# New stage orders on four engines for a fused graph-attention, graph-convolution and LSTM kernel

**Trace summary.** How to read it: one execution, slowest core, us unless ns; L and a number is a source line. 1 busy time by engine, 2 the same in 40 slices (tenths; PEclk the granted TensorE clock), 3 DMA queues, 4 the chain that set the end, 5 groups by cost and what they waited for, 6 DMA issues and landing times. The chain is left out here.

```text
span 362.6 us, 9487 instructions; the slowest of 8 cores (361.1 to 362.6 us)
## 1 busy us (share of the span) xinstructions
PE 345.6 (95%) x2813; PEld 291.6 (80%) x2813; DVE 294.4 (81%) x1417; ACT 304.3 (84%) x762; POOL 232.3 (64%) x368
## 2 busy tenths in 40 slices
PE   8998899999999999999999999999999998999994
PEld 3765698898998998989999899888764447679994
DVE  6779899899999998999999999987675436447766
ACT  2778799899999999999999999996779955578774
POOL 7347898988889787898888987789610003700232
PEclk9999999999999999999999999999999999999997
DMA  3369665353563634637436354300007000000001
GB/s 94 80 159 219 186 166 136 79 127 89 118 157 100 155 88 118 156 87 167 108 99 163 96 125 103 73 2 4 1 2 231 0 0 2 0 3 1 0 2 58
DMA packets 19300, 32.22 MB, mean 89 GB/s; under 512 B 4017, under 2 KB 5426, under 8 KB 19122
## 3 DMA queue, kind: packets, MB, share of 16 engines
q1 hardware_dynamic: 19106, 31.43, 35.2%
q10 hardware_dynamic: 144, 0.20, 0.2%
HBM read 11.43 MB, written 0.52 MB: 33 GB/s over the span
## 5 line engine op out<-in xcount | busy, mean ns | idle before, releaser
L1484 ACT ACTIVATE work_a<-work_a 128x128 f32<-128x128 f32 x256 | 82.2, 409 | 0.9 <-DVE work_a L1649 0.8
L1649 DVE CUSTOM_DVE_ANT_0 work_a<-bank,mask 128x128 f32<-128x128 f32 x256 | 58.9, 286 | 0.6 <-issue 0.4
L1258 PE MATMUL bank<-w_l,work_a 128*128 128x128 f32 x384 | 52.2, 279 | 0.7 <-ACT work_a L1445 0.7
L1258 PEld LDWEIGHTS bank<-w_l,work_a 128*128 128x128 f32 x384 | 47.1, 191 | 1.1 <-ACT work_a L1445 0.8
L1571 DVE SCALAR_TENSOR_TENSOR probs_lo<-bank,probs_hi 128x512 f16<-128x512 f32 x64 | 43.6, 682 | 0.5 <-ACT probs_hi L1439 0.4
L1439 ACT ACTIVATE probs_hi<-bank 128x512 f16<-128x512 f32 x64 | 38.7, 605 | 2.9 <-PE bank L1267 2.8
L1267 PE MATMUL bank<-ident,work_a 128*128 128x128 f32 x256 | 39.1, 275 | 1.5 <-DVE probs_lo L1571 1.5
L1343 PE MATMUL bank<-k_head,q_pairs 128*128 128x256 f32 x240 | 38.1, 290 | 2.0 <-issue 1.8
L1343 PEld LDWEIGHTS bank<-k_head,q_pairs 128*128 128x128 f32 x240 | 32.8, 189 | 4.1 <-issue 2.6
L1445 ACT COPY work_a<-bank 128x384 f32<-128x384 f32 x64 | 31.2, 488 | 5.8 <-PE bank L1231 3.1
L1750 POOL TENSOR_TENSOR work_a<-work_a,neg_half_wide 128x4 f32<-128x4 f32 (+1 forms) x34 | 33.2, 977 | 2.7
(11 more groups left out here) (204 smaller groups left out, 1015.6 us busy)
## 6 DMA issues: line engine op xcount, KB each, us to landing
q_pairs<-q_parts SPq DMA_DIRECT2D x60, 128.0 KB, 2.3
k_head<-k_parts SPq DMA_DIRECT2D x60, 128.0 KB, 2.4
work_a<-in_xt SPq DMA_DIRECT2D x16, 256.0 KB, 3.8
work_a<-in_x SPq DMA_DIRECT2D x16, 256.0 KB, 4.0
k_head<-k_parts SPq DMA_DIRECT2D x60, 64.0 KB, 2.0
lstm_w<-in_lstm_w SPq DMA_DIRECT2D x1, 2048.0 KB, 10.3
out<-fin SPq DMA_DIRECT2D x2, 192.0 KB, 2.1
wqkv<-in_wqkv ACTq DMA_DIRECT2D x1, 192.0 KB, 3.6
```

The lines of the kernel that those rows point to most:

```text
L1258: mm = pe.matmul(z_bank(y)[:, b * D:(b + 1) * D], agg3[:, b % 2, k * N:(k + 1) * N], w_l1[:, k, :], start=(k == 0), stop=(k == 2))
L1484: e = act.activation(scores[:, b % 2, cols], scores[:, b % 2, cols], ACT.Exp, bias=neg_max[:, b % 2, h:h + 1], scale=-1.0)
L1649: op = dve.tensor_tensor_reduce(scores[:, b % 2, cols], (S0, S1)[b % 2][:, cols], mask[:], -1.0, 3.0e38, ALU.add, ALU.min, neg_max[:, b % ...
```

**Starting point.**

- time, median of 3: 365.52 us
- the profiled execution's span: 362.6 us (cores 361.1 to 362.6)
- PE busy: 345.6 us (95%)
- ACT, DVE, POOL busy: 304.3, 294.4, 232.3 us
- granted PE clock, slowest core: 0.995
- chain that ended last, by engine: PE 22%, POOL 5%, DVE 4%, ACT 4%

**Reference program.**

```python
# L0: 4 heads of masked attention
scores = einsum('bhid,bhjd->bhij', q, k) / sqrt(32) + mask
out = einsum('bhij,bhjd->bhid', softmax(scores), v)
# L1: diagonal, upper and lower part of adj, each with its own weights
out = adj_0 @ (x @ W[0]) + adj_1 @ (x @ W[1]) + adj_2 @ (x @ W[2]) + bias
# L2: normalised adjacency, then two linear layers, each with a batch norm over all 64*128 rows
h = relu(batchnorm(A_hat @ x @ W1.T + b1));  out = batchnorm(h @ W2.T + b2)
# L3: two graph layers, then LSTMs over windows of p = 1, 2, 3, 4 nodes (10 steps in all)
h = relu(adj @ (x @ Wg0 + bg0));  h = relu(adj @ (h @ Wg1 + bg1))
for p in (1, 2, 3, 4): h[:, p-1::p] = lstm_last(windows of p nodes of h)
```

**Modification.** The tables of all four engines get another order; no instruction is added or removed. `FILL_*`, `TURN_*` and `DRAIN_*` of PE, ACT, DVE and POOL and `TAIL_*` of PE, ACT and DVE are replaced. Its core:

```diff
         TURN_PE = (
-            ("attend", 1), ("neighbours", -3), ("aggregate", -5), ("scores", 4), ("scores", 5), ("transpose", 3),
-            ("attend", 2), ("queries", 2), ("scores", 6), ("keys", 2), ("aggregate", -4), ("attend", 3),
-            ("transpose", 4), ("mix", -5), ("scores", 7), ("aggregate", -3), ("hidden", -3), ("aggregate", -2),
-            ("transpose", 5), ("mix", -4), ("attend", 4), ("mix", -3), ("mix", -2), ("values", 2), ("transpose", 6))
+            ("attend", 1), ("neighbours", -3), ("aggregate", -5), ("scores", 4), ("transpose", 3), ("queries", 2),
+            ("attend", 2), ("scores", 5), ("keys", 2), ("scores", 6), ("aggregate", -4), ("attend", 3),
+            ("transpose", 4), ("mix", -5), ("hidden", -3), ("aggregate", -3), ("scores", 7), ("mix", -4),
+            ("aggregate", -2), ("attend", 4), ("transpose", 5), ("values", 2), ("mix", -3), ("mix", -2),
+            ("transpose", 6))
         TURN_ACT = (
-            ("v_first", 1), ("probs_high", 2), ("exp", 3), ("v_second", 1), ("agg_high", -3), ("x1_high_0", -1),
-            ("x1_high_1", -1), ("probs_high", 3), ("sums_out", -5), ("exp", 4), ("q_high", 2), ("k_high", 2),
-            ("q_full", 2), ("sums_out", -4), ("probs_high", 4), ("exp", 5), ("sums_out", -3), ("exp", 6),
-            ("hidden_out_0", -3), ("probs_high", 5), ("sums_out", -2), ("hidden_out_1", -3), ("x2_apply", -2))
+            ("v_first", 1), ("probs_high", 2), ("exp", 3), ("agg_high", -3), ("sums_out", -5), ("v_second", 1),
+            ("probs_high", 3), ("q_high", 2), ("x1_high_0", -1), ("exp", 4), ("k_high", 2), ("q_full", 2),
+            ("x1_high_1", -1), ("exp", 5), ("sums_out", -4), ("probs_high", 4), ("hidden_out_0", -3),
+            ("sums_out", -3), ("hidden_out_1", -3), ("exp", 6), ("sums_out", -2), ("probs_high", 5),
+            ("x2_apply", -2))
         TURN_POOL = (
-            ("x1_low_0", -2), ("x1_low_1", -2), ("xt_high", 2), ("x1_biased", -3), ("q_low", 1), ("first_sum", -1),
-            ("xt_low", 2), ("x2_rstd", -3), ("x1_rstd", -1), ("x1_apply", -1), ("v_third", 1))
+            ("x1_low_0", -2), ("x1_biased", -3), ("q_low", 1), ("x1_low_1", -2), ("first_sum", -1), ("x2_rstd", -3),
+            ("xt_high", 2), ("xt_low", 2), ("x1_rstd", -1), ("x1_apply", -1), ("v_third", 1))
...
         FILL_PE = (
-            ("keys", 0), ("queries", 0), ("scores", 0), ("values", 0), ("scores", 1), ("keys", 1), ("queries", 1),
+            ("keys", 0), ("queries", 0), ("scores", 0), ("values", 0), ("keys", 1), ("scores", 1), ("queries", 1),
...
         FILL_POOL = (
-            ("xt_high", 1), ("xt_low", 1), ("split_adjacency", 0), ("q_low", 1), ("v_third", 0), ("degree_power", 0),
-            ("xt_high", 2), ("xt_low", 2), ("q_low", 2), ("late_split", 0), ("v_third", 1), ("xt_high", 3),
-            ("xt_low", 3), ("first_sum", 0), ("x1_rstd", 0), ("x1_apply", 0), ("q_low", 3), ("xt_high", 4),
+            ("split_adjacency", 0), ("xt_high", 1), ("xt_low", 1), ("degree_power", 0), ("xt_high", 2),
+            ("v_third", 0), ("q_low", 1), ("xt_low", 2), ("q_low", 2), ("xt_high", 3), ("v_third", 1), ("xt_low", 3),
+            ("first_sum", 0), ("late_split", 0), ("x1_rstd", 0), ("x1_apply", 0), ("q_low", 3), ("x1_low_0", 0),
...
         TAIL_PE = (
-            ("ahead", 0), ("ahead", 1), ("ahead", 2), ("ahead", 3), ("sum", 0), ("sum", 1), ("u0", 0), ("sum", 2),
-            ("u0", 1), ("sum", 3), ("u0", 2), ("u0", 3), ("v0", 0), ("v0", 1), ("u1", 0), ("u1", 1), ("v1", 0),
-            ("v0", 2), ("v1", 1), ("v0", 3), ("u1", 2), ("u1", 3), ("input0", 0), ("v1", 2), ("v1", 3), ("input1", 0),
+            ("ahead", 0), ("ahead", 1), ("ahead", 2), ("sum", 0), ("sum", 1), ("ahead", 3), ("sum", 2), ("u0", 0),
+            ("sum", 3), ("u0", 1), ("u0", 2), ("v0", 0), ("u0", 3), ("v0", 1), ("u1", 0), ("v0", 2), ("u1", 1),
+            ("v0", 3), ("u1", 2), ("v1", 0), ("u1", 3), ("v1", 1), ("v1", 2), ("v1", 3), ("input0", 0),
+            ("input1", 0), ("input0", 1), ("input0", 2), ("input1", 1), ("hidden0", 2), ("input1", 2),
...
         TAIL_ACT = (
-            ("ybn", 0), ("ybn", 1), ("ybn", 2), ("ybn", 3), ("sigmoid", 0), ("s2", 0), ("s2", 1), ("s2", 2), ("v0", 0),
-            ("s2", 3), ("v0", 1), ("v0", 2), ("v1", 0), ("v1", 1), ("v0", 3), ("gates0", 0), ("v1", 2), ("v1", 3),
-            ("tanh0", 0), ("gates1", 0), ("xt", 0), ("gates0", 1), ("tanh1", 0), ("xt", 1), ("tanh0", 1), ("gates1", 1), ("tanh1", 1),
+            ("ybn", 0), ("ybn", 1), ("ybn", 2), ("ybn", 3), ("s2", 0), ("s2", 1), ("v0", 0), ("s2", 2), ("v0", 1),
+            ("v0", 2), ("s2", 3), ("v0", 3), ("v1", 0), ("v1", 1), ("v1", 2), ("v1", 3), ("gates0", 0), ("tanh0", 0),
+            ("gates1", 0), ("xt", 0), ("gates0", 1), ("sigmoid", 0), ("tanh0", 1), ("tanh1", 0), ("xt", 1),
```

More of the change, by code:

```diff
@@ L364, in build @@
-        TURN_DVE = (
[L365 to L369, removed]
+            ("attend", 1), ("neighbours", -3), ("aggregate", -5), ("scores", 4), ("transpose", 3), ("queries", 2),
@@ new lines, in build @@
+        TURN_DVE = (
+            ("agg_low", -4), ("max", 0), ("attention_scale", -2), ("attention_out", -2), ("probs_low", -1),
+            ("max", 1), ("k_low", 1), ("attention_scale", -1), ("max", 2), ("second_sum", -3), ("attention_out", -1),
+            ("x2_stats", -3), ("x2_moments", -3), ("probs_low", 0), ("hidden_stats_1", -5), ("attention_scale", 0),
+            ("x1_stats", -1), ("attention_out", 0), ("probs_low", 1), ("x1_moments", -1), ("max", 3), ("v_left", 1),
+            ("probs_low", 2), ("attention_scale", 1), ("hidden_stats_0", -4), ("attention_out", 1))
@@ L378, in build @@
[L378 to L397, removed]
-        FILL_ACT = (
[L399 to L417, removed]
@@ L418, in build @@
-        FILL_DVE = (
[L419 to L425, removed]
-            ("attention_scale", 5), ("probs_low", 6), ("attention_out", 5), ("max", 8), ("max", 9), ("k_low", 3),
-            ("probs_low", 7), ("attention_scale", 6), ("attention_out", 6), ("max", 10), ("attention_scale", 7),
-            ("probs_low", 8), ("attention_out", 7), ("v_left", 3), ("attention_scale", 8), ("probs_low", 9),
-            ("x1_stats", 1), ("attention_out", 8), ("x1_moments", 1), ("max", 11), ("k_low", 4), ("probs_low", 10),
-            ("attention_scale", 9), ("max", 12), ("attention_out", 9), ("max", 13), ("probs_low", 11),
-            ("attention_scale", 10), ("second_sum", 0), ("attention_out", 10), ("x2_stats", 0), ("max", 14),
-            ("x2_moments", 0), ("probs_low", 12), ("attention_scale", 11), ("attention_out", 11), ("v_left", 4),
-            ("probs_low", 13), ("attention_scale", 12), ("max", 15), ("attention_out", 12), ("x1_stats", 2),
-            ("probs_low", 14), ("attention_scale", 13), ("x1_moments", 2), ("attention_out", 13), ("max", 16),
-            ("agg_low", 0), ("attention_scale", 14), ("attention_out", 14), ("probs_low", 15), ("max", 17),
-            ("attention_scale", 15), ("k_low", 5), ("second_sum", 1), ("attention_out", 15), ("max", 18),
-            ("probs_low", 16), ("x2_stats", 1), ("x1_stats", 3), ("x2_moments", 1), ("attention_scale", 16),
-            ("attention_out", 16), ("probs_low", 17), ("x1_moments", 3), ("v_left", 5), ("max", 19),
-            ("attention_scale", 17), ("hidden_stats_0", 0), ("probs_low", 18), ("attention_out", 17))
@@ L440, in build @@
-        FILL_POOL = (
-            ("xt_high", 1), ("xt_low", 1), ("split_adjacency", 0), ("q_low", 1), ("v_third", 0), ("degree_power", 0),
-            ("xt_high", 2), ("xt_low", 2), ("q_low", 2), ("late_split", 0), ("v_third", 1), ("xt_high", 3),
-            ("xt_low", 3), ("first_sum", 0), ("x1_rstd", 0), ("x1_apply", 0), ("q_low", 3), ("xt_high", 4),
[6 rows of a table removed]
-        DRAIN_PE = (
-            ("attend", 57), ("neighbours", 11), ("aggregate", 51), ("scores", 60), ("scores", 61), ("attend", 58),
-            ("transpose", 59), ("mix", 51), ("aggregate", 52), ("scores", 62), ("transpose", 60), ("aggregate", 53),
-            ("attend", 59), ("mix", 52), ("hidden", 11), ("aggregate", 54), ("mix", 53), ("transpose", 61),
-            ("attend", 60), ("aggregate", 55), ("mix", 54), ("scores", 63), ("transpose", 62), ("attend", 61),
-            ("mix", 55), ("neighbours", 12), ("attend", 62), ("aggregate", 56), ("transpose", 63), ("aggregate", 57),
-            ("aggregate", 58), ("aggregate", 59), ("attend", 63), ("mix", 56), ("mix", 57), ("aggregate", 60),
-            ("mix", 58), ("mix", 59), ("aggregate", 61), ("hidden", 12), ("mix", 60), ("mix", 61), ("aggregate", 62),
-            ("aggregate", 63), ("neighbours", 13), ("mix", 62), ("mix", 63), ("neighbours", 14), ("hidden", 13),
-            ("neighbours", 15), ("hidden", 14), ("neighbours", 16), ("hidden", 15), ("hidden", 16))
@@ L460, in build @@
-        DRAIN_ACT = (
-            ("v_first", 15), ("probs_high", 58), ("exp", 59), ("agg_high", 11), ("v_second", 15), ("sums_out", 51),
```

(124 more changed lines are left out.)

**After the run.** The changed kernel takes 354.54 us (median of 4 runs, 354.34 to 354.68) against 366.44 us of the kernel before in the same comparison (median of 4, 364.31 to 367.92).

The account below looks back on a forecast made before the run. The prediction took TensorE to bound the kernel where most of the change acts. Fill -1.0, drain -0.5, turns +0.5 and graph part +0.5 summed to -0.5 us, so 365.0 us, range 359.8 to 369.8.

Parts of the forecast that it names:

- In the turns TensorE has nothing left to give.: Turns: TensorE counted as full, 39.28 of 40 us busy in one stretch and 40.00 in another.
- Only idle time of TensorE can be won.: Whole kernel: engine work stays the same, so gains come only from TensorE's idle time, which lies at the ends.
- 0.5 us of loss on the turns: Turns: 0.5 us allowed as lost, since any wait a new order brings into a turn is lost nine times over.
- way to faster: Fill and drain lose most of their 7.2 us of idle time; chance 0.24 of faster by over 1%.
- Fill 1.0 us, drain 0.5 us: Fill and drain: about a fifth of the fill's 5.4 us idle and a quarter of the drain's won back, by judgement.
- The graph part, 0.5 us lost: Graph part: v1's 1.05 us now precede the first LSTM product, so part of u1's 0.56 us wait appears; 0.5 us lost.
- The table load counts nothing: Graph part: the 1.28 us table load moves behind the last v1, covered by the other chain's 2.81 us of products.
- The strongest way to slower: Turns: transpose 6 waits 0.6 us in each of nine, 5.4 us, giving 370.4 us; chance 0.25 of slower by over 1%.

**Why the prediction was wrong.**

The kernel got 3.2% faster (354.54 against 366.44 us, ratio 0.9684, interval 0.9643 to 0.9725), where 365.0 us was forecast and 359.8 us was the lower bound. The main cause: fill and turns in matched new orders took away short waits of TensorE that its busy time did not show. With only these two put in, the kernel ran at 0.9826 of the time before (0.9794 to 0.9858), over half of the gain. The graph and LSTM tables alone gave 0.9935 (0.9909 to 0.9960). The rest, 0.8%, is a difference and has no run of its own; in the traces it lies in the last turn and the drain.

- **"In the turns TensorE has nothing left to give."** This step failed. It read 39.28 and 40.00 us busy of 40 as full. Nine turns took 135.47 us before and 132.22 us after, and the same floor of about 131.3 us, each stage at its shortest, stands under both. Matmuls overlap and their ends are modelled in the profile, so a wait of a few tenths can disappear in the busy time. The windows of just these nine turns, on the slowest core of the kernel before and then of the kernel after, show it (PE is TensorE's matmuls, PEld its weight loads):

```profile
92.05:227.55 135.50, 134.56 (x1298) 124.59 (x1296) 129.33 (x684) 131.22 (x344) 114.40 (x170) 1.00 0.51 123
89.24:221.48 132.24, 132.24 (x1299) 122.77 (x1297) 128.55 (x688) 131.13 (x343) 115.98 (x172) 1.00 0.51 125
```

  The matmuls' busy time itself fell by 2.3 us for the same work, from 99.3% of the stretch to 100% of a shorter one, so most of the waits had been counted as busy. The Trainium skill (Perfetto Trace Analysis, Identifying the Most-Contended Engine) says that the matmuls' busy share is a poor measure of how near TensorE is to its limit and points to the weight loads' share beside the share of peak work. The trace agrees on the first: 99.3% hid 3.3 us. The weight loads' share stood at 91.9% before and 92.8% after; it left room, but rose by 0.9 points where the turns became 2.4% shorter.
- **"Only idle time of TensorE can be won."** The same slip put the forecast's 0.5 us of loss on the turns where 3.25 us were won. 1.35 us of it were 32 of 72 first scores of a group that waited for their queries' and keys' layout DMAs to land; 1 of 72 does so after. The rest were short waits, mostly under 0.3 us, behind transpose 3, attend 1 and others. Even if fill and drain had lost all 7.2 us of idle time that the forecast counted there, its way to faster, the kernel would have taken 358.3 us.
- **Fill 1.0 us, drain 0.5 us.** Right in sign, too small. The fill gave 2.06 us up to attend 17 and 0.93 us at the seam behind it, the drain 1.63 us. The first of these is uncertain by about a microsecond: up to attend 17 five kernels with the old fill took 75.2 to 76.8 us and three with the new one 73.1 to 73.8 us. What no part shows by itself is the seam: with only the turn tables changed, attend 17 to 21 took 18.06 us, with only the fill tables 18.14 us, with neither 16.28 us and with both 15.35 us. The four groups of tables, each put in alone, gave 1.25% in sum, together 3.16%.
- **The graph part, 0.5 us lost.** Wrong in sign: 2.29 us won, and the tail tables alone show the same 2.3 us. One half of the reading came true: the first LSTM product starts 0.47 us later after the first y_bn activation (10.31 in place of 9.84 us), since the last v1 products now stand ahead of it. But before, that product held up these v1 products and with them the second chain, whose first product followed 4.20 us behind; now it follows 2.58 us behind, in one block of 5.32 us, and so starts 1.15 us sooner. Moving only that product behind v1 gave 0.4 us, as the first product then came at 11.08 us; the other changes in the order of the graph products are worth the 0.77 us from there to 10.31 us. Which of them does it was not taken apart. The forecast had no term for the LSTM steps behind the first, whose order changes too: 1.06 us of the gain lies there, and which move does that is open as well.
- **The table load counts nothing.** Right: 1.28 us from 305.57 us, and the two products of 5.32 us run on beneath it. The Trainium skill (ScalarE: Activation LUTs, What ACT_TABLE_LOAD costs) gives 1283 ns for the load and about 1380 ns more for a drain. The first agrees with the trace; the second does not show here, as the load starts 0.02 us after the activation ahead of it ends and the next activation starts 0.02 us after the load.
- **The strongest way to slower, a wait at transpose 6 of 0.6 us in each turn.** It did not come: transpose 6 keeps its slot of 0.44 us in every turn. Only TensorE's side of it was new; on ScalarE exp 6 stood ahead of probs_high 5 in the old order too. Its price, 370.4 us, also lay outside the stated range, which ended at 369.8 us.

**What to carry to other kernels.**

Before calling a stretch full, divide it by repeats: compare the same turn's length from turn to turn, and the sum of each stage's shortest slot with the mean turn; here 4.2 us of waits lay in stretches that were 98 to 100% busy. Orders of several engines are one thing: a new order of one stretch should be tried together with its neighbours, as two tables that each gave 0.3% or nothing gave 1.7% together. And where a chain of DMAs is issued one by one, give its consumer room for a late issue, not only for the median one.

**What the runs showed of the hardware.**

- One issue of a layout DMA by SyncE takes 0.5 to 0.7 us as a rule, but 41 of 864 took 1.1 to 2.4 us with the old orders and 39 of 864 took 1.2 to 2.1 us with the new. After the start of the last of twelve issues the landing came 2.4 us later in the median before and 2.5 us after, at most 3.7 and 4.4 us. What the longer ones wait for no run here shows. The Trainium skill (DMA: Bandwidth & Descriptors, Anatomy of one DMA), which describes DMAs issued on GpSimd's path, puts the fixed cost of a DMA, most of it the wait for the write's receipt, at about 2 us. These DMAs are issued by SyncE; the profile's median of 2.4 us for 128 KB is near that figure.
- The fill varies more from core to core with its old order: attend 5 to 9 took 12.5 to 15.9 us over the cores of five kernels with the old fill, and 12.2 to 13.4 us over those of three with the new one, but for one core at 15.13 us. The longest ones of the old fill waited for a landing again, of group 2: up to 2.9 us at its first scores. 38 of the 40 cores with the old fill started these scores about 0.1 us after the landing, 9 of the 24 with the new one.
- Where the turns are even, the fill alone sets the cores apart. With only the turn tables changed, the 8 cores took 74.6 to 78.2 us up to attend 17 and 286.1 to 286.4 us from there to the end.
